# One shared add target, joined bf16 expert weights, and the bf16 logistic moved to ScalarE in a four-layer expert kernel

**Profiler page.** One profiled execution on the slowest core, in us unless ns is written; L12 is line 12 of the kernel. 1 busy time (PEld: TensorE's weight loads), 2 busy tenths in 40 slices (PEclk: granted clock), 3 DMA queues, 4 the chain that ended last, 5 costly groups with the idle time before them and its releaser, 6 DMA issues. The chain is left out here.

```text
span 3684.0 us, 44959 instructions
## 1 busy us (share of the span) xinstructions
PE 1973.7 (54%) x8359; PEld 1057.9 (29%) x8360; DVE 2379.6 (65%) x3316; ACT 1064.4 (29%) x1935; POOL 1795.7 (49%) x1938
## 2 busy tenths in 40 slices
PE   0000003149999999951411077777544545449994
PEld 0000002125555555531211033333222323223331
DVE  5686885138888888855675377787667787722222
ACT  0001000024444444410111066665434444421110
POOL 0004551645555555546067355655667777533332
PEclk9999998579999999975655599998866666669997
DMA  8875778444344343236732265545382221129997
GB/s 214 197 174 124 154 148 306 172 157 147 118 153 134 134 166 110 79 100 179 308 113 111 89 193 173 158 150 181 110 237 87 74 61 47 31 80 281 279 278 241
DMA packets 233829, 575.43 MB, mean 156 GB/s; under 512 B 75469, under 2 KB 100686, under 8 KB 224916
## 3 DMA queue, kind: packets, MB, share of 16 engines
q1 hardware_dynamic: 148148, 330.42, 28.8%
q0 software_dynamic: 60976, 187.20, 17.4%
q10 hardware_dynamic: 24624, 56.90, 6.3%
HBM read 645.34 MB, written 298.04 MB: 256 GB/s over the span
## 5 line engine op out<-in xcount | busy, mean ns | idle before, releaser
L1447 PE MATMUL tiles_ps_g<-tiles_wgu,tiles_xgT 128*128 (+1 forms) x2056 | 618.5, 438 | 0.3
L1465 PE MATMUL tiles_ps_y<-tiles_wd,tiles_midT 128*128 (+2 forms) x1222 | 512.1, 536 | 5.8
L1862 POOL TENSOR_TENSOR all_hT<-all_hT 128x512 f32<-128x512 f32 x192 | 327.8, 1716 | 76.9 <-DVE all_hT L1801 69.4
L1447 PEld LDWEIGHTS tiles_ps_g<-tiles_wgu,tiles_xgT 128*128 128x128 f32 (+2 forms) x2056 | 282.7, 144 | 195.1 <-issue 83.1
L1489 ACT ACTIVATE tiles_xgT<-tiles_ps_x 128x512 bf16<-128x512 bf16 (+2 forms) x353 | 197.0, 558 | 480.0 <-PE tiles_ps_x L1435 479.7
L1414 POOL DMA_DIRECT2D l_y_rows<-tiles_y x289 | 164.3, 568 | 315.1 <-DVE tiles_y L1553 295.7
L732 POOL DMA_INDIRECT l_x_rows<-send_rows,send_picked x208 | 213.7, 1027 | 139.2 <-DVE send_picked L700 76.1
L1447 PE MATMUL tiles_ps_u<-tiles_wgu,tiles_xgT 128*128 x776 | 266.1, 486 | 0.0
L1539 DVE RECIPROCAL tiles_den<-tiles_den 128x192 bf16<-128x192 bf16 x192 | 259.8, 1353 | 6.6
L1465 PEld LDWEIGHTS tiles_ps_y<-tiles_wd,tiles_midT 128*128 128x128 f32 (+2 forms) x1222 | 170.4, 150 | 170.1 <-issue 148.8
L1501 ACT ACTIVATE tiles_sil<-tiles_ps_g 128x384 f32<-128x384 f32 (+1 forms) x161 | 68.2, 424 | 488.8 <-PE tiles_ps_u L1447 337.9
(11 more groups left out here) (303 smaller groups left out, 4605.6 us busy)
## 6 DMA issues: line engine op xcount, KB each, us to landing
tiles_wgu<-l_gate_up SPq DMA_DIRECT2D x97, 1536.0 KB
tiles_wd<-l_down SPq DMA_DIRECT2D x97, 768.0 KB
tiles_wgu<-l_gate_up_bf SPq DMA_DIRECT2D x192, 384.0 KB
l_x_rows<-route_zeros SPq DMA_DIRECT2D x24, 2048.0 KB, 29.8
tiles_wgu<-in_l_gate_up SPq DMA_DIRECT2D x64, 768.0 KB
tiles_wd<-l_down_bf SPq DMA_DIRECT2D x192, 192.0 KB
l_gate_up<-unpack_gate_up_out ACTq DMA_DIRECT2D x68, 384.0 KB
tiles_xg<-l_x_rows SPq DMA_DIRECT2D x97, 256.0 KB, 3.3
```

The lines of the kernel that those rows point to most:

```text
L1447: last = pe.matmul(ps[b][:, 0:hi - lo], xgT[t.j][:, kt, :], home(wgu, at, kt)[:, lo:hi], start=kt == 0, stop=kt == CT - 1)
L1465: last = pe.matmul(ps_y[t.j % 2][:, :], midT[t.j][:, c, :], home(wd, at, c), start=c == 0, stop=c == IC - 1)
L1862: add = lambda a, b: pool.tensor_tensor(a, a, b, ALU.add).then_inc(self.sums, 1)
```

**Starting point.**

| what | value |
| --- | --- |
| profiled execution, its span | 3685.63 us, 3684.0 us |
| busy over the span: PE, DVE, ACT, POOL | 54%, 65%, 29%, 49% |
| start of the weights' unpacking; its first VectorE instruction on data | 4.53 us; 18.16 us |
| layer 0 tiles, 828 to 1564 us: PE busy, clock | 100%, 1.00 |
| layer 1 tiles, about 2115 to 2650 us | 192 tiles |
| mean ns of one in the tiles: ACT copy L1489, copy L1497, exp L1499, copy L1507; DVE reciprocal L1539; POOL product L1382, store L1414 | 558, 490, 363, 379; 1353; 542, 568 |
| chain, about 2669 to 3300 us; first 92 us of it | DMA busy 92%, later 11% to 30% |
| layer 3 tiles, about 3300 to 3640 us | 64 tiles, PE 98% to 100% busy, DMA 97% to 100% |
| first load of `total_stage`; end of the span | 3650.2 us; 3684.0 us |

**Computes.**

```python
# x: 4 x 512 tokens x 512, float32
x = x + L0_ffn(mix(x, f, w0, u0, cond))   # 16 experts + 1 shared, fp4 weights, top 4, inner 384
x = x + L1_ffn(mix(x, f, w1, u1, cond))   # 64 experts, bfloat16, top 8, inner 192 (below)
x = x + L2_ffn(mix(x, f, w2, u2, cond))   # dense, weights and rows rounded to fp8, inner 1408
x = x + L3_ffn(mix(x, f, w3, u3, cond))   # 64 experts, float32, top 8, capacity 64 (below)
# mix: sigmoid(x) * (ratio of two decayed scans of exp(f)) * (0.8 + 0.2 * sigmoid(sum(cond)))

def L1_ffn(h):                            # all three products in bfloat16
    w, e = top_k(softmax(h @ gate_w), 8); w /= sum(w)
    rows = h.bf16 sorted by expert
    mid = silu(rows @ gate[e]) * (rows @ up[e])      # silu is x * logistic(x), in bfloat16
    return sum over the 8 picks of w * (mid @ down[e])

def L3_ffn(h):                            # float32, at most 64 rows an expert
    y = (silu(xg @ w1.T) * (xg @ v1.T)) @ w2         # xg: [64 experts, 64 rows, 512]
    return zeros.at[token_of_row].add(y * weight_of_row)
```

**Change tried.** In layer 1 the gate/up and down weights of an expert lie in one HBM row and are fetched by one transfer into a ring of eight places; 32 rows of the down part are filled with zeros in the first stage. The plan's fields are put in another order, and each reader takes only the two or three that it uses. The rows of a tile are fetched ahead of the weights, one tile earlier. The copy of the transposed rows goes to VectorE, the reciprocal becomes exp(-ln(1+exp(-x))) on ScalarE. In layer 3 there is one target for the adds, the output itself, and `total_stage` is gone; an add waits for all before it. ScalarE's function tables are loaded by hand ahead of the waits.

```diff
-EXPERT, HOME, OLD_HOME, FRESH = range(4)
+EXPERT, FRESH, HOME, OLD_HOME = range(4)
...
-    def read(self, eng, n):
-        row = self.plan[0:1, bass.ds(n, 1), :].rearrange("a n f -> a (n f)")
+    def __init__(self, nc, plan, r):
+        self.nc, self.plan, self.total, self.count = nc, plan, r.total, r.homes
+
+    def read(self, eng, n, first, last):
+        row = self.plan[0:1, bass.ds(n, 1), first:last + 1].rearrange("a n f -> a (n f)")
...
-        fields = self.read(eng, n)
-        return self.within(fields[EXPERT], self.total - 1), self.within(fields[HOME], RING - 1), self.within(fields[FRESH], 1)
+        expert, fresh, home = self.read(eng, n, EXPERT, HOME)
+        return self.within(expert, self.total - 1), self.within(home, self.count - 1), self.within(fresh, 1)
 
     def homes(self, eng, n):
-        fields = self.read(eng, n)
-        return self.within(fields[HOME], RING - 1), self.within(fields[OLD_HOME], RING - 1)
+        home, old_home = self.read(eng, n, HOME, OLD_HOME)
+        return self.within(home, self.count - 1), self.within(old_home, self.count - 1)
...
-            sp.dma_start(sums[0][TOKENS:, :], blank[:, 0:DIM]).then_inc(filled, 16)
-            sp.dma_start(sums[1].rearrange("(a p) n -> p a n", p=r_out.tile),
-                         blank[:, 0:DIM].unsqueeze(1).broadcast_to([r_out.tile, TOKENS // r_out.tile + 1, DIM])).then_inc(filled, 16)
+            sp.dma_start(out_rows[TOKENS:, :], blank[:, 0:DIM]).then_inc(filled, 16)
...
-            sp.wait_ge(filled, 48)
+                    sp.dma_start(out_rows[i * P:(i + 1) * P, :], xrow[i % 2][:, :]).then_inc(stored[i % 2], 16)
+            sp.wait_ge(filled, 32)
...
             def gate(i):
+                act.preload_act_table_set(SILU)
...
+        if d_dram is None:
+            both, split = s.sb("both", [P, r.homes, CT * 2 * inner + IC * DIM], dtype), CT * 2 * inner
+            wgu = both[:, :, 0:split].rearrange("p h (k n) -> p h k n", k=CT)
+            wd = both[0:IP, :, split:].rearrange("p h (k n) -> p h k n", k=IC)
+        else:
+            wgu, wd = s.sb("wgu", [P, RING, CT, 2 * inner], dtype), s.sb("wd", [IP, RING, IC, DIM], dtype)
...
+            def rows(t):
+
+                if sums is not None:
+                    after(sp, facts_kept, 2 * (t.n - RING + 1))
+                s.apart(sp, x_turned, t.n - RING + 1)
+                sp.dma_start(xg[t.j][:, :], x_rows[bass.ds(t.n * T, T), :]).then_inc(xg_in[t.j], 16)
+
+            rows(Tile(0, 0))
+
             def step(t, turn, k):
+                ahead = t.back(-1)
+                if ahead.exists(n_t):
+                    rows(ahead)
                 if t.exists(n_t):
-                    if planned:
+                    if d_dram is None:
+                        e, at, fresh = planned.load_of(sp, t.n)
+                        after(sp, gu_done, t.n - RING + 1)
+                        sp.dma_start(both[:, bass.ds(at, 1), :].rearrange("p a n -> p (a n)"),
+                                     gu_dram[bass.ds(e, 1), :, :].rearrange("e p n -> (e p) n"), cond=fresh).then_inc(gu_in[t.j], 16)
...
-                    if sums is not None:
-                        after(sp, facts_kept, 2 * (t.n - RING + 1))
-                    sp.dma_start(xg[t.j][:, :], x_rows[bass.ds(t.n * T, T), :]).then_inc(xg_in[t.j], 16)
...
-                pool.wait_ge(chain, 2 * t.n + 2)
+                pool.wait_ge(inverted, 2 * t.n + 2)
                 pool.tensor_tensor(sil[t.j][:, :], den[t.j][:, :], gu[t.j][:, 0:inner], ALU.mult).then_inc(gated, 1)
...
             def add(d):
 
-                after(pool, summed[d.j % 2], 16 * (2 * d.q + d.j // 2))
+                after(pool, summed, 16 * d.n)
                 s.apart(pool, y_kept, d.n + 1)
-                pool.indirect_dma_start(sums[d.j % 2], bass.IndirectOffsetOnAxis(ap=ids[d.j][:, :], axis=0), y[d.j][:, :], None,
-                                        compute_op=ALU.add).then_inc(summed[d.j % 2], 16)
+                pool.indirect_dma_start(sums, bass.IndirectOffsetOnAxis(ap=ids[d.j][:, :], axis=0), y[d.j][:, :], None,
+                                        compute_op=ALU.add).then_inc(summed, 16)
...
+        def keep_x(eng, t):
+            eng.wait_ge(x_turned, t.n + 1)
+
+            after(eng, gu_done, t.n - RING + 1)
+            if low:
+                eng.tensor_copy(xgT[t.j][:, :, :], ps_x[:, :, :]).then_inc(x_kept, 1)
+            else:
+                eng.activation(xgT[t.j][:, :, :], ps_x[:, :, :], ACT.Copy).then_inc(x_kept, 1)
...
+            def invert(t):
+                act.wait_ge(chain, t.n + 1)
+                act.activation(logs[t.j][:, :], den[t.j][:, :], ACT.Ln).then_inc(inverted, 1)
+                act.wait_ge(inverted, 2 * t.n + 1)
+                act.activation(den[t.j][:, :], logs[t.j][:, :], ACT.Exp, scale=-1.0).then_inc(inverted, 1)
...
+                if low and t.exists(n_t):
+                    invert(t)
...
                     dve.tensor_scalar(den[t.j][:, :], sil[t.j][:, :], 1.0, None, ALU.add).then_inc(chain, 1)
-                    dve.wait_ge(chain, 2 * t.n + 1)
-                    with nc.allow_low_precision("the reference's logistic is in bfloat16"):
-                        dve.reciprocal(den[t.j][:, :], den[t.j][:, :]).then_inc(chain, 1)
...
+                ahead = t.back(-1)
+                if low and ahead.exists(n_t):
+                    keep_x(dve, ahead)
...
-def total_stage(nc, name, sums, out_rows):
-
-    N, WIDE = 4, 4 * DIM
...
+    r0, r1, r3 = Route(16, 17, 4, P), Route(64, 64, 8, P, seq_major=True, homes=8), Route(64, 64, 8, 64, capacity=64, seq_major=True)
...
+    l1_w = scratch("l1_weights_bf", [experts, P, split + l1_down.shape[2]], BF16)
+    l1_gu, l1_dn, l1_pad = l1_w[:, :, 0:split], l1_w[:, 0:down_rows, split:], l1_w[:, down_rows:, split:]
...
+                sp.wait_ge(pad_ready, 1)
+                sp.dma_start(l1_pad.rearrange("e p n -> p e n"), pad[:, :].unsqueeze(1).broadcast_to([P - down_rows, experts, l1_down.shape[2]]))\
+                  .then_inc(padded, 16)
                 sp.wait_ge(constants_in, 48)
+                sp.wait_ge(padded, 16)
...
-        tiles_stage(nc, "tiles3", r3, FP32, 192, ident, x_rows, None, l3_gate_up, l3_down, sums=sums)
-        total_stage(nc, "total", sums, out_rows)
+                        ratios[1], ratios[2], l3_router, x_rows, out_rows)
+
+        tiles_stage(nc, "tiles3", r3, FP32, 192, ident, x_rows, None, l3_gate_up, l3_down, sums=out_rows)
```

More of the change, by code:

```diff
@@ L17 @@
 TILES = COLS // SEQ
+EXP, SIGMOID, SILU, LN_EXP = "exp_and_others", "sigmoid_and_others", "silu_and_others", "natural_log_exp_and_others"
 class Stage:
@@ L112, in _ @@
         def _(act):
+            act.preload_act_table_set(EXP)
             act.wait_ge(small_in, 48)
@@ L116, in _ @@
             act.activation(dw[:, :, :], ew[:, :, :], ACT.Exp, scale=-1.0).then_inc(exps, 1)
+            act.preload_act_table_set(SIGMOID)
             act.wait_ge(tf_sum, 1)
@@ L381, with __init__ @@
 class Route:
-    def __init__(self, routed, total, top, tile, capacity=None, seq_major=False):
+    def __init__(self, routed, total, top, tile, capacity=None, seq_major=False, homes=4):
+        self.homes = homes
         self.routed, self.total, self.top, self.tile, self.capacity, self.seq_major = routed, total, top, tile, capacity, seq_major
@@ L638, in _ @@
             then(dve.tensor_copy(order_i[:, :], order[:, :]))
-            dve.tensor_scalar(column(HOME), order_i[:, :], RING - 1, None, ALU.bitwise_and)
-            then(dve.tensor_scalar(plan[:, LAG:n_t + LAG, OLD_HOME], order_i[:, :], RING - 1, None, ALU.bitwise_and))
+            dve.tensor_scalar(column(HOME), order_i[:, :], r.homes - 1, None, ALU.bitwise_and)
+            then(dve.tensor_scalar(plan[:, LAG:n_t + LAG, OLD_HOME], order_i[:, :], r.homes - 1, None, ALU.bitwise_and))
 def send_turns(eng, tile_work, side, side_turn, turns=None):
@@ L936, in _ @@
                 if step == 2:
-                    pool.wait_ge(filled, 48)
+                    pool.wait_ge(filled, 32)
                 if real(step - 2):
@@ L1077, in sigmoid_out @@
             def sigmoid_out(i):
+                if i == TT - 1:
+                    act.preload_act_table_set(SIGMOID)
                 act.wait_ge(y_added, i + 1)
@@ L1318, in tiles_stage @@
             ids, share = ring("ids", [T, 1], INT32), ring("share", [T, 1])
-            facts_kept, summed = s.sem("facts_kept"), [s.sem(f"summed{j}") for j in range(2)]
+            facts_kept, summed = s.sem("facts_kept"), s.sem("summed")
         sil, mid, midT, y = ring("sil", [T, inner]), ring("mid", [T, inner]), ring("midT", [IP, IC, T]), ring("y", [T, DIM])
         if low:
-            gu, den = ring("gu", [T, 2 * inner]), ring("den", [T, inner])
+            gu, den, logs = ring("gu", [T, 2 * inner]), ring("den", [T, inner]), ring("logs", [T, inner], FP32)
         ps_x = s.ps("ps_x", [P, CT, T], dtype)
@@ L1328, in tiles_stage @@
```

(41 more changed lines are left out.)

15 lines of the change are left out of this document (6 added, 9 removed).

**Outcome.** The kernel now needs 1.1% more time.

| | before | after |
| --- | --- | --- |
| median (lowest to highest), 4 runs each | 3685.71 us (3685.31 to 3690.54) | 3730.70 us (3725.33 to 3733.20) |
| ratio to before, 95% interval | | 1.0114 (1.0099 to 1.0128) |
| span of the profiled execution | 3684.0 us | 3729.2 us |
| busy: PE, DVE, ACT, POOL | 54%, 65%, 29%, 49% | 53%, 59%, 31%, 48% |

What follows compares the result with a forecast made beforehand. The prediction took SyncE's plan reads to pace layer 1, with ScalarE and PE the next limit. Its terms gave 3686 - 86 - 34 - 13 + 25 + 35 = 3613 us; it predicted 3610 us, range 3560 to 3665 us.

Steps and rivals of the forecast that it cites:

- the predicted sum of 3613 us: Whole kernel: 3686 - 86 - 34 - 13 + 25 + 35 = 3613 us, given as a prediction of 3610 us.
- The change takes 86 us off layer 1: Layer 1: a tile goes from 2.75 to 2.3 us, so 192 x 0.45 = 86 us come off.
- SyncE with its two plan reads paced the kernel before: Layer 1: no engine is full; SyncE paces it, its row load coming every 2.90 us, with 0.93 and 0.97 us reads.
- a read of fewer fields was taken to be shorter: Layer 1: one plan read and one issue go, the other read shortens, so SyncE needs about 1.6 us.
- ScalarE's 1958 ns with PE's 1.9 us were taken as the next limit: Layer 1: ScalarE's passes sum to 1958 ns, the next limit beside PE's 1.9 us; with gaps 2.3 us a tile.
- The first stage costs 25 us: First stage: it waits for the input and a 4.2 MB zero fill before the unpacking starts, 25 us on.
- Layer 3 costs 35 us, the final stage gives 34 us: Layer 3: one target makes adds wait, 64 x 0.55 = 35 us on; the final stage's 34 us go whole.
- the landing got shorter when only one add was in flight: Layer 3: landing should shorten from 7.5 us as transfers thin out, taken as 5.8 us a tile against 5.25.
- The chain's fill gives 13 us: Chain: its fill is 4.2 MB less at about 240 GB/s, in front of its first gather, 13 us off.
- The tables loaded by hand give nothing: ScalarE's function tables: their loads are hidden already or stay in series, so nothing is gained.

**Why the prediction was wrong.**

**The main cause.** The kernel is 45 us slower because weights joined in one HBM row cost 54 us before layer 1 starts, and layer 1, which was to pay for it, gave only 11 us: TensorE's shortened plan read took 37 us of its gain. With TensorE reading four fields again and nothing else changed, layer 1 fell from 512.9 to 475.5 us and the kernel from 3730.7 to 3695.8 us, level with the kernel before (ratio 1.0011). A chain stretched by 12 us is the third part. With both reads at four fields and the chain's table load put back behind the first copy, the kernel took 3677.7 us, 0.33% below the kernel before.

Of the 118 us between the predicted sum of 3613 us and the measurement, layer 1 is 75 us, the mixing stage 33 us, the chain's tables 12 us and the chain's fill 12 to 13 us; smaller gains elsewhere took about 15 us off.

**"The change takes 86 us off layer 1": mis-sized, 11 us measured.** That SyncE with its two plan reads paced the kernel before was borne out. With two tensors and reads of four fields, layer 1 took 524.9 us (523.8 before), though VectorE had lost its reciprocal; with one joined transfer and TensorE's long read it took 475.5 us. The failed steps are two. First, a read of fewer fields was taken to be shorter. SyncE's register load of three fields took 669 ns where four took 298 to 322 ns, and its whole gap from the row load to the weight load was 1.20 us against 0.83 to 0.94 us; with two such reads a tile layer 1 took 672.3 us. TensorE's load of two fields took 533 ns where four took 332 ns. Second, ScalarE's 1958 ns with PE's 1.9 us were taken as the next limit, at 2.3 us a tile, and TensorE's own plan read had no term. A tile took 2.69 us, with TensorE idle 0.76 us ahead of its transposes, where that read stands. With the long read it was 2.49 us (475.5/191), still above 2.3, and 0.56 us idle. The 201 ns by which TensorE's load differs come to 38 us over 191 intervals, against the 37.4 us measured.

The Trainium skill (Runtime: NRT & Kernel Launch, section Instruction fetch mechanics) puts a register load at about 200 ns per register even in bulk, and says this of the runtime's own loads. Carried over to this kernel, whose plan lies in an on-chip tile, it gives an estimate of 0.6 us for three fields and 0.8 us for four, so the short read would be the cheaper one. Here the measurement decides: the load of three took 669 ns, of four 298 to 332 ns. The Trainium skill (DMA: Bandwidth & Descriptors, section Latency and other measured facts) also states a floor of about 600 ns for a `tensor_load`. The traces do not agree with that either, as the loads of four fields in layer 1 had a median of 332 ns or less in every kernel.

**"The first stage costs 25 us": right, 22 us.** In the changed kernel the unpacking's first load is issued at 34.47 us, after the wait for the fill, and at 4.53 us in the kernel before. The wait is not the only thing that holds it. With the wait for the zero fill moved to just ahead of layer 1, the unpacking began only 2.4 us earlier and the kernel took 3730.6 us, since the 4.2 MB of the fill stood in front of the first loads: the first issue took 14.30 us and the group behind it 14.07 us.

**Missing from the sum: the mixing stage, 33 us.** The prediction priced the joined row where it is read and where its padding is written, but not where its data is written. The rounding transfers for 37 MB became 32,967 packets in place of 1,733, as their targets were no longer contiguous. GpSimd issues them between its products: the 13 rounds without a stop got 0.58 us longer (18.15 us on average against a median of 17.57 us), and in the other two GpSimd stood for 15.8 and 8.2 us ahead of an issue. With the two tensors put back, the packets were 1,738 and the stage 263.2 us again, exactly as before. The tables loaded by hand were still there, so they are not the cause.

**"Layer 3 costs 35 us, the final stage gives 34 us": both right in mechanism, 28 us and 34 us measured.** With two tables and the final stage back in place, the adds took 26.4 us less, the end 33.7 us more, and the kernel about 8 us more. As forecast the landing got shorter when only one add was in flight, from 7.5 to about 5.2 us, and a tile took 5.52 us where 5.8 us were forecast.

**"The chain's fill gives 13 us": wrong, at most 2 us.** With the 4.2 MB back in the fill, the first row copy of the chain came at 2778.7 us, without it at 2778.0 us. The step that failed is that the fill stands in front of the chain's first gather. In the kernel before, GpSimd issues that gather at 2658.84 us and SyncE the table's fill at 2704.98 us, 46 us later. With the table back, the DMA engines were 95% busy from 2770 to 2780 us against 5% without it, so the bytes took their time, but nothing on the chain waited for them. The term's working was off as well: 4.2 MB at 240 GB/s are 17.5 us, not 13.

**"The tables loaded by hand give nothing": wrong, 12 us lost in the chain.** Ahead of the gate, ScalarE was not idle. The silu table load now stands ahead of the first copy of u, which frees a PSUM buffer. The timeline of the changed kernel:

```profile
3063.19 1.28 ACT L1060 ACT_TABLE_LOAD   x1
3064.48 0.55 ACT L1064 ACTIVATE chain_u<-chain_ps_u,chain_hscale 128x352 f32<-128x352 f32 x1
3065.18 0.76 PE L982 MATMUL chain_ps_g<-float_qwT,chain_qhT 128*128 128x352 bf16 x4 [1.01 <-ACT chain_u L1064]
```

The copy waits for the load, and TensorE waits 1.01 us for the copy. With the load behind the first copy the chain took 528.2 us in place of 541.0 us; in the other kernels that kept the load ahead of it the chain took 538.6 to 541.1 us. Its 1283 ns is the figure of the Trainium skill (ScalarE: Activation LUTs, section What ACT_TABLE_LOAD costs), and the trace agrees with 1.28 us for each.

**Open.** Why a load of three or two fields takes longer than one of four isn't settled. On SyncE both reads start at the first field, so there the count alone made the difference; on TensorE count and start within the row changed together, and they weren't tried apart. Nor is it shown why TensorE's read isn't covered by the matmuls ahead of it: moved behind the four transposes, its gap moved with it, and layer 1 took 519.9 us. Why GpSimd stood ahead of just two of its issues in the mixing stage isn't shown either.

**What to carry to other kernels.**

Joining two tensors to save a transfer is paid by whoever writes them, so count the packets, the issuing engine's time and the padding there before the gain at the reader; here, with all reads at four fields, joining saved 51 us in layer 1 (524.9 to 473.5) and made it start 59 us later (2111.9 to 2170.8). A shorter register read is not a faster one until it is measured, and on an engine whose queue runs close to its work its length is part of the pace. Where the profile shows an idle engine that waits for nothing, its `TENSOR_LOAD` rows are worth a look. A table load moved ahead of a wait delays everything behind it on that engine, so it belongs ahead of a real idle stretch, not ahead of a copy that frees a buffer.

**What was not expected of the hardware.**

- The register load of four neighbouring 4-byte plan fields took 298 to 322 ns on SyncE and 331 to 332 ns on TensorE, of three fields 669 to 682 ns on SyncE, of two fields 533 or 534 ns on TensorE (medians by kernel in 100 us of layer 1). With the address work around it, SyncE's gap was 0.83 to 0.94 us with four fields and 1.20 to 1.37 us with three. TensorE's read of two fields cost layer 1 37 us over 192 tiles against four.
- Rounding transfers between HBM tensors went from 1,733 to 32,967 packets for 37 MB when the target rows were 5,120 bytes apart instead of contiguous; GpSimd's issue of the down part grew from 0.51 to 0.98 us, its landing from 13.8 to 26.0 us.
- An indirect add of 64 rows landed in about 5.2 us alone and in 7.5 us beside another one, so that halving the adds in flight cost only 9% of layer 3's pace (347.8 against 319.4 us).
